# Convolution, LayerNorm and gated FFN on eight cores: zero-padded closing products, the gate chain and the LN2 closing spread out, six output tiles

### Which function is being tuned?

```python
# u: (2, 8192, 4096); the S4 part is one causal convolution along the 4096 channels of each token
y = irfft(rfft(u, n) * rfft(K, n), n)[..., :L] + D[0] * u
x = layernorm(u + y)                                        # LN1, over 4096 features
base  = einsum('bsi,oi->bso', x, W) + b                     # 4096 x 4096
gates = softmax(einsum('bsi,ei->bse', x, Wr))               # 4 experts
proj  = einsum('bsi,eri->bser', x, A)                       # rank 8 each
lora  = einsum('bse,bseo->bso', gates * 2, einsum('bser,eor->bseo', proj, Bm))
out = layernorm(x + base + lora)                            # LN2
```

### What does the change do?

Five things change together. `auxb` and `aux` get 128 rows in place of 34; rows 34 to 127 are set to zero once, and the closing product contracts over all 128. The steps of the first group's chain move to later chunks of the second group (`chain_t1` from chunk 2 to 3, `chain_var` 3 to 4, and so on to `chain_aux` 8 to 11). LN2's closing of pass 0 goes from the end of pass 0's statistics into chunks 4 to 11 of pass 1's first group. Four normalised output tiles are done in chunks 12 to 15 of pass 1's second group, through six output tiles in place of two; the extra four lie in `R`, and the weight ring of pass 1 shrinks from 14 slots to 12 (`NX = 6`). The FFN's first products are put in another order around the second group's chain.

```diff
-        auxb = [sb(f"auxb{i}", [34, 512], BF16) for i in range(2)]
-        aux = sb("aux", [34, 1024], BF16)
+        auxb = [sb(f"auxb{i}", [128, 512], BF16) for i in range(2)]
+        aux = sb("aux", [128, 1024], BF16)
...
-            s = k % (NR + 8)
+            s = k % (NR + NX)
...
             def tail(tb):
                 V.wait_ge(a_l2, 16 + 2 * (tb + 1))
+                if tb == 0:
+                    V.wait_ge(pe_wf, 120)
...
+            for i in range(2):
+                V.memset(auxb[i][:, :], 0.0).then_inc(v_zero, 1)
+            V.memset(aux[:, :], 0.0).then_inc(v_zero, 1)
...
                 for c in range(16):
                     conv(h0, c)
+                    if p == 1 and 4 <= c < 12:
+                        ln2_aggr(0, c - 4)
                 for c in range(16):
                     conv(h1, c)
-                    if c == 3:
+                    if c == 4:
                         chain_var(h0)
-                    elif c == 4:
+                    elif c == 6:
                         chain_logits(h0)
-                    elif c == 5:
+                    elif c == 8:
                         chain_gates(h0)
                     if 4 <= c < 12:
                         centre(h0, c - 4)
+                    elif p == 1 and c >= 12:
+                        normalise(0, c - 12, c - 11)
...
                 if p == 1:
-                    normalise(0, 0)
+                    normalise(0, 4, 8)
...
-                if p == 0:
-                    for tb in range(8):
-                        ln2_aggr(p, tb)
+
+        def out_tile(k):
+
+            if k % 6 < 2:
+                return outf[k % 6][:, :]
+            first = NCH * TT + NX * 2048 + (k % 6 - 2) * 1024
+            return R[:, first:first + 1024].bitcast(F32)
...
-                    if h0 == 2 and 3 <= c < 11:
-                        ln2_scal(0, c - 3)
+                    if h0 == 2 and 5 <= c < 13:
+                        ln2_scal(0, c - 5)
...
-                    elif c == 3:
+                    elif c == 5:
                         chain_sigma(h0)
-                    elif c == 5:
+                    elif c == 7:
                         chain_exp(h0)
-                    elif c == 8:
+                    elif c == 11:
                         chain_aux(h0)
...
-                    elif c == 2:
+                    elif c == 3:
                         chain_t1(h0)
-                    elif c == 7:
+                    elif c == 10:
                         chain_t2(h0)
...
                 stats(h1, 15)
-                T.wait_ge(a_st, 2 * (h1 + 1))
-                ffn(p, 0, 0, (1,))
-                ffn(p, 0, 1, (0, 1))
+                ffn(p, 0, 1, (0,))
                 chain_mean(h1)
                 ffn(p, 0, 1, (2, 3))
                 chain_t1(h1)
+                ffn(p, 0, 0, (1,))
+                ffn(p, 0, 1, (1,))
                 for itg in range(2, 6):
                     ffn(p, 0, itg, first4)
-                for itg in range(3):
+                for itg in range(2):
                     ffn(p, 0, itg, (4, 5, 6))
                 chain_t2(h1)
+                for itg in range(2, 4):
+                    ffn(p, 0, itg, (4, 5, 6))
                 T.wait_ge(a_aux, h1 + 1)
...
-                G.dma_start(out=auxb[os % 2][:, :], in_=AP(abd.ap().tensor, os * 512, [[D4, 34], [1, 512]])).then_inc(
+                G.dma_start(out=auxb[os % 2][0:34, :], in_=AP(abd.ap().tensor, os * 512, [[D4, 34], [1, 512]])).then_inc(
```

More of the change, by code:

```diff
@@ L18 @@
 NR = 6
+NX = 6
 CW = 37
@@ L107, in build_nc @@
         d_w = [sem(f"d_w{i}") for i in range(NR)]
-        d_x = [sem(f"d_x{i}") for i in range(8)]
+        d_x = [sem(f"d_x{i}") for i in range(NX)]
         d_ab = [sem(f"d_ab{i}") for i in range(2)]
-        d_o = [sem(f"d_o{i}") for i in range(2)]
+        d_o = [sem(f"d_o{i}") for i in range(6)]
         d_t = [sem(f"d_t{i}") for i in range(6)]
@@ L118, in build_nc @@
             sem(n) for n in ("a_cv", "a_sq", "a_cs", "a_st", "a_mB", "a_s", "a_e", "a_aux", "a_ev", "a_l2", "a_tn"))
-        (v_r, v_cen, v_var, v_c36, v_lg, v_at, v_id, v_bn, v_l2, v_nb, v_nm, v_tn, v_seq) = (
+        (v_r, v_cen, v_var, v_c36, v_lg, v_at, v_id, v_bn, v_l2, v_nb, v_nm, v_tn, v_zero, v_seq) = (
             sem(n) for n in ("v_r", "v_cen", "v_var", "v_c36", "v_lg", "v_at", "v_id", "v_bn", "v_l2", "v_nb", "v_nm",
-                             "v_tn", "v_seq"))
+                             "v_tn", "v_zero", "v_seq"))
         def rt(h, it, n=1):
@@ L132, in w_at @@
                 return wr, (k % NR) * 2048, d_w[k % NR], 16 * (k // NR + 1)
-            s = k % (NR + 8)
+            s = k % (NR + NX)
             if s < NR:
-                return wr, s * 2048, d_w[s], 16 * ((63 - s) // NR + 1 + k // (NR + 8) + 1)
-            return R, NCH * TT + (s - NR) * 2048, d_x[s - NR], 16 * (k // (NR + 8) + 1)
+                return wr, s * 2048, d_w[s], 16 * ((63 - s) // NR + 1 + k // (NR + NX) + 1)
+            return R, NCH * TT + (s - NR) * 2048, d_x[s - NR], 16 * (k // (NR + NX) + 1)
         mark = {}
@@ L449, in ln2_aggr, with normalise @@
                                        OP.mult, OP.add).then_inc(v_l2, 1)
-            def normalise(p, os):
-                for tb in range(8):
-                    k = 8 * os + tb
+            def normalise(p, first, last):
+                for k in range(first, last):
+                    os, tb = k // 8, k % 8
                     V.wait_ge(a_l2, 16 * p + 2 * (tb + 1))
-                    if k >= 2:
-                        V.wait_ge(d_o[k % 2], 16 * (k // 2))
-                    V.tensor_scalar(outf[k % 2][:, :], scr_of(tb, os), bnagg[:, 2 * tb:2 * tb + 1], rs8[:, tb:tb + 1],
+                    if k >= 6:
+                        V.wait_ge(d_o[k % 6], 16 * (k // 6))
+                    V.tensor_scalar(out_tile(k), scr_of(tb, os), bnagg[:, 2 * tb:2 * tb + 1], rs8[:, tb:tb + 1],
                                     OP.subtract, op1=OP.mult).then_inc(v_nm, 1)
@@ L468, in tail @@
                         V.wait_ge(d_t[k % 6], 16 * (k // 6))
-                    elif k == 0:
-                        V.wait_ge(pe_wf, 120)
                     V.tensor_scalar(tail_out(k), scr[:, tb * D4 + q * 1024:tb * D4 + (q + 1) * 1024],
                                     bnagg[:, 2 * tb:2 * tb + 1], rs8[:, tb:tb + 1], OP.subtract, op1=OP.mult).then_inc(v_tn, 1)
+            for i in range(2):
+                V.memset(auxb[i][:, :], 0.0).then_inc(v_zero, 1)
+            V.memset(aux[:, :], 0.0).then_inc(v_zero, 1)
             V.wait_ge(d_eyeb, 16)
@@ L504, in vector_main @@
                     if p == 1 and os < 7:
-                        normalise(0, os + 1)
+                        normalise(0, 8 * os + 8, 8 * os + 16)
                     for tb in range(8):
@@ L509, in vector_main @@
                             ln2_aggr(p, tb)
+                            if tb == 0:
+                                for i in range(6):
+                                    V.wait_ge(d_o[i], 16 * len(range(i, 64, 6)))
                             tail(tb)
-                if p == 0:
-                    for tb in range(8):
-                        ln2_aggr(p, tb)
+        def out_tile(k):
[3 more added lines that the diff above has]
+            return R[:, first:first + 1024].bitcast(F32)
         def tail_out(k):
-            first = NCH * TT + 4096 + (k % 6) * 2048
+            i = k % 6
+            if i < 2:
+                return wr[:, (4 + i) * 2048:(5 + i) * 2048].bitcast(F32)
+            first = NCH * TT + (i - 2 if i < 4 else i + 2) * 2048
             return R[:, first:first + 2048].bitcast(F32)
@@ L560, in chain_aux @@
                 S.wait_ge(pe_t2, h + 1)
-                S.copy(aux[:, 512 * (h % 2):512 * (h % 2) + 512], ps[7][0:34, :]).then_inc(a_aux, 1)
+                if h == 0:
+                    S.wait_ge(v_zero, 3)
+                S.copy(aux[0:34, 512 * (h % 2):512 * (h % 2) + 512], ps[7][0:34, :]).then_inc(a_aux, 1)
             def ln2_scal(p, tb):
@@ L575, in tail @@
                         S.wait_ge(d_t[k % 6], 16 * (k // 6))
-                    elif k == 1:
-                        S.wait_ge(pe_wf, 120)
                     S.activation(tail_out(k), scr[:, tb * D4 + q * 1024:tb * D4 + (q + 1) * 1024], AF.Identity,
@@ L774, in tensor_main @@
                 chain_t1(h1)
+                ffn(p, 0, 0, (1,))
+                ffn(p, 0, 1, (1,))
                 for itg in range(2, 6):
                     ffn(p, 0, itg, first4)
-                for itg in range(3):
+                for itg in range(2):
                     ffn(p, 0, itg, (4, 5, 6))
                 chain_t2(h1)
+                for itg in range(2, 4):
+                    ffn(p, 0, itg, (4, 5, 6))
                 T.wait_ge(a_aux, h1 + 1)
-                for itg in range(3):
+                for itg in range(4):
                     ffn(p, 0, itg, (7,))
-                for itg in range(3, 6):
+                for itg in range(4, 6):
```

(16 more changed lines are left out.)

### What does the profiler show before the change?

The page is one execution under the profiler, slowest core; times in us unless marked ns, Lnnn a source line. Parts: engine busy times, 40 slices in busy tenths (PEclk is TensorE's granted clock), DMA queues, the critical chain, the costliest instruction groups (busy, mean ns, idle before and its releaser), DMA issues.

```text
span 1209.2 us, 13700 instructions; the slowest of 8 cores (1203.5 to 1209.2 us)
## 1 busy us (share of the span) xinstructions
PE 1146.0 (95%) x5099; PEld 508.5 (42%) x5200; DVE 297.1 (25%) x571; ACT 223.3 (18%) x430; POOL 86.4 (7%) x167
## 2 busy tenths in 40 slices
PE   6798899999999999999989899999999999999996
PEld 5543344444444444444424344434444444444442
DVE  4345631010101010101045555031121212121243
ACT  1265501010101010101036550101010101010143
POOL 3000001000000000000030000100000000000000
PEclk9899999999999999999989999999999999999998
DMA  8994008544454545445169702974738374744077
GB/s 135 171 172 86 1 3 128 81 71 71 71 72 69 81 67 81 70 71 71 18 96 171 119 1 80 179 143 71 148 63 158 68 143 67 146 80 94 1 278 278
DMA packets 37025, 120.09 MB, mean 99 GB/s; under 512 B 4864, under 2 KB 5984, under 8 KB 34912
## 3 DMA queue, kind: packets, MB, share of 16 engines
q0 software_dynamic: 22192, 84.82, 46.6%
q1 hardware_dynamic: 14768, 34.39, 8.0%
HBM read 170.45 MB, written 33.55 MB: 169 GB/s over the span
## 4 chain that ended last, share of the span: by engine, by line
PE 87%; DVE 4%; DMA 3%; issue 3%; ACT 2%; DVEq 0%; ACTq 0%; SPq 0%
PE ps L622 84%; DMA o<-outf 3%; PE ps L276 2%; ACT sq L531 1%; DVE R L381 1%; DVE R L383 0%; DVE R L387 0%; DVE bnbuf L442 0%; DVE outf L457 0%; DVE bnagg L446 0%; ACT sq L529 0%; DVE band L247 0%; DMA small_sb<-small 0%; ACT mB L544 0%; PE ps L706 0%
## 5 line engine op out<-in xcount | busy, mean ns | idle before, releaser
L622 PE MATMUL ps<-wr,R 128*128 128x512 bf16 x2945 | 663.2, 379 | 8.6 <-ACT stat L538 2.9
L622 PEld LDWEIGHTS ps<-wr,R 128*128 128x128 bf16 x3008 | 285.9, 98 | 360.5 <-issue 30.0
L622 PE MATMUL ps<-R 128*128 128x512 bf16 x1067 | 242.4, 381 | 4.1 <-DVE R L438 2.8
L442 DVE BATCH_NORM_STATS2 bnbuf<-scr 128x6 f32<-128x512 bf16 x128 | 88.1, 693 | 589.3 <-ACT scr L612 589.3
L612 ACT CAST scr<-ps 128x512 bf16<-128x512 f32 x128 | 75.0, 586 | 778.0 <-PE ps L622 778.0
L622 PEld LDWEIGHTS ps<-R 128*128 128x128 bf16 x1088 | 104.2, 98 | 132.4 <-issue 12.7
L820 POOL DMA_DIRECT2D wr<-w x94 | 50.0, 539 | 754.8 <-PE ps L622 742.9
L457 DVE TENSOR_SCALAR outf<-scr,bnagg,ln2c 128x512 f32<-128x512 bf16 x64 | 34.0, 545 | 139.3 <-DMA o<-outf 138.2
L381 DVE CAST R<-ps 128x512 bf16<-128x512 f32 x64 | 44.2, 690 | 75.8 <-PE ps L622 73.2
L622 PE MATMUL ps<-R,catb 128*128 128x512 bf16 (+2 forms) x126 | 49.2, 390 | 12.6 <-ACT sq L531 10.4
L529 ACT ACTIVATE sq<-R 128x512 bf16<-128x512 bf16 x64 | 40.3, 630 | 76.5 <-DVE R L383 35.2
(11 more groups left out here) (150 smaller groups left out, 337.0 us busy)
## 6 DMA issues: line engine op xcount, KB each, us to landing
wr<-w POOLq DMA_DIRECT2D x94, 512.0 KB, 5.9
R<-w POOLq DMA_DIRECT2D x34, 512.0 KB, 7.1
R<-u POOLq DMA_DIRECT2D x16, 1024.0 KB, 31.6
o<-outf SPq DMA_DIRECT2D x64, 256.0 KB, 6.0
o<-R SPq DMA_DIRECT2D x32, 512.0 KB, 4.8
auxb<-lora_bias POOLq DMA_DIRECT2D x16, 34.0 KB, 5.4
masks<-levels SPq DMA_DIRECT2D x1, 512.0 KB, 5.2
catb<-cat POOLq DMA_DIRECT2D x1, 296.0 KB, 28.9
```

The costliest lines, as they stand in the source:

```text
L442: V.bn_stats(bnbuf[:, tb * 48 + os * 6:tb * 48 + os * 6 + 6], scr_of(tb, os)).then_inc(v_bn, 1)
L622: return T.matmul(out, lhsT, rhs, start=start, stop=stop)
```

### How long did it take before?

| what | value |
|---|---|
| time, median of three runs | 1209.5 us |
| profiled execution: its own time / span of its slowest core | 1210.26 us / 1209.2 us |
| span of the other cores | 1203.5 to 1208.1 us |
| TensorE (PE) busy | 1146.0 us, 95% of the span |
| VectorE (DVE) / ScalarE (ACT) busy | 297.1 / 223.3 us |
| PE waits for `stat` of ScalarE (L538) | 2.9 us in two waits |
| PE waits for `aux` of ScalarE (L561) | 2.1 us in two waits |
| VectorE before `outf`, waiting for the output transfer | 138.2 us |
| granted TensorE clock, 105 to 120 us | 0.89 |
| granted TensorE clock, 240 to 600 us | 1.00 |
| first / last closing product starts at | 199.1 / 1196.9 us |

### Faster or slower?

Run time went down by 3.9%.

The kernel after the change takes 1161.26 us (median of four runs, 1160.41 to 1162.59) against 1209.5 us for the kernel before. The ratio is 0.9605 with a 95% interval of 0.9586 to 0.9624, so it is faster by about 48 us. In some executions the cores of one die run at a lower granted clock and the time is longer (one of the kernel before took 1433.66 us); the medians and ratios in this document leave these out.

The account below looks back on a forecast made before the run. TensorE, busy for 95% of the span, was taken as the bound. Closings 27, waits 12 and clock 4, less 1 for the memsets, sum to 42 us saved, so 1167 us, 8 times in 10 between 1157 and 1182.

Parts of the forecast that it names:

- The closings: In TensorE's stream, the 34-row product costs 0.21 us extra; with 128 rows all of it goes, 128 times, 27 us.
- The waits: TensorE's waits for squares, mean, identity, sums and aux total 16.9 us; 12 us counted as saved.
- the longest wait for the squares: Between 615 and 630 us, pass 0's LN2 closing holds VectorE: 4.9 us, which fits beside the copies if spread over chunks.
- new short waits: Waits of TensorE expected to stay after the change, so 12 us were counted of 16.9 us.
- The clock behind the waits: TensorE's lowered clock after waits loses 2.1 + 1.65 + 1.65 us; 4 us counted back.
- The prediction's windows: Three 15 us windows, one between 105 and 120 us, with TensorE's clock at 0.86, 0.89 and 0.89.
- The memsets: At the kernel's start, they were claimed to cost about 1 us.
- The output tiles and the weight ring: Six tiles free VectorE, which TensorE hardly waits for; the smaller ring should not matter, 12 slots lying far ahead.
- The wait for the identity: One TensorE wait of 2.8 us, listed among those shortened by other products in between or VectorE free earlier.
- The way to a slower end: LN2 and output work delays VectorE's copies, fewer slots starve the FFN; pass 1 chunks wait about 1.5 us; about 1225 us.

### Why was the prediction right, and which terms were mis-sized?

The prediction was 1167 us (1157 to 1182), and 1161.26 us was measured. The main cause of the gain is the shape of the closing products: with 34 rows put back alone, the kernel took 1187.86 us, 26.6 us more, which is over half of the 48 us. The other terms of the sum were right in kind and too small, all on the same side, so the near hit does not come from errors that cancelled.

**The closings: right in size and reason.** The prediction read from the timeline that a closing of 34 rows and its four neighbours took 1.29 us where five products of one shape take 1.08 us, and counted 128 x 0.21 = 27 us; 26.6 us was measured. The runs show what the price is for. With the 34-row closings put back to back in groups of eight, 30 changes of shape are left of 128, and the stretch from the first convolution product to the last closing rose by 6.1 us in place of 26.6 us. With 96 rows the stretch rose by 0.5 us only (ratio to before 0.9612 against 0.9605). The price is therefore paid where products of 34 rows and of 128 rows meet: there the weight load does not run under the product before. In the kernel before, TensorE's weight loads paused for 0.42 us ahead of each closing, and its load started together with its own product; with 96 rows the load ended before its product started. The Trainium skill, "TensorEngine Tiling (Array Packing)", Key Properties, says that a change of tiling mode drains TensorE, and its section Tiling Modes lists modes of 128, 64 and 32 rows. The 30 idle spells for the 30 groups and single closings agree with such a drain, and 96 rows, which fit none of the smaller modes, had none; that a plain product of 34 rows is run in a smaller mode is not shown by any trace. The same skill's page "TensorE: Matmul & The Clock Gate", Why this matters for your kernels, says that one product of 32 rows takes the time of one of 128; here that held for 34 rows among products of their own shape, 0.22 us apart, and not alone among full ones, where such a product cost 0.43 us.

**The waits: right in kind, too small.** The prediction counted 12 us of waits and 4 us of clock, less 1 us for the memsets, 15 us in all. On core 0 the stretch became 46.7 us shorter, so 20.1 us came from outside the closings. Undoing the spread of LN2's closing alone gave back 7.0 us, undoing the order of the two gate chains and of the first FFN products 13.7 us; with 26.6 us for the closings and -0.5 us for the output tiles this sums to 46.8 us. The term that was mis-sized most is that of the waits. It took only the longest wait for the squares (4.9 us of 10.4 us) and left out the wait of 1.65 us for the squares in each first group's gate chain; then it took off 5 us for new short waits. On core 0 TensorE's waits from the first convolution product on, without the one before it, sum to 22.0 us before (squares 10.4, mean 4.0, sums 2.9, aux 2.1, copies 2.0, carry 0.3, issue 0.3) and 7.5 us after (squares 4.3, copies 2.0, identity 0.6, carry 0.4, issue 0.2): 14.5 us less. (The view gives 1.2 us for issue before; 0.9 us of it, in five places, are products without a record.)

**The clock behind the waits: right in kind, too small.** The other 5.6 us are, by subtraction, products that had run at half the clock after a wait. The timeline agrees: on core 0 of the kernel before, the granted clock is 0.50 for 3.4 us behind each of the two waits for the mean and for 6.8 us at the longest one for the squares, and the products in these stretches start up to 0.43 us apart in place of 0.22 us, which adds up to about 6.0 us. The prediction's windows gave 5.4 us, of which it counted 4; they left out the window from 630 to 645 us, where the granted clock was 0.92, and counted as lost some time in which TensorE was waiting anyway.

**The memsets: too large.** They are 1.9 us of VectorE's time (0.485, 0.485 and 0.912 us) and were counted as 1 us. From the first convolution product to the first product of the statistics core 0 needed 4.5 us before and 4.7 us after, so 0.2 us at most.

**The output tiles and the weight ring.** That the smaller ring would not matter was right: PE has no wait for weights after the change. With two tiles, 14 slots and the old place of the normalising the kernel took 1161.58 us: the tiles brought nothing that can be measured beside the other parts. They even added a wait of 0.6 us: one of the tiles is normalised right before VectorE adds the identity to the first weights of pass 1. In the run with two tiles this wait is absent, and the stretch was 0.5 us shorter. The wait for the identity (2.8 us) that the prediction put among its savings occurred in the profile of before on two cores of eight, the slowest among them. On that core the stretch was 4.9 us longer than on core 0, of which this wait and 3.4 us at half the clock behind it make about 4.5 us. In the run with two tiles no core waited for an identity in pass 1, and core 1 missed the long wait by 1.0 us. Whether the six tiles or the other parts remove it stays open.

**The way to a slower end** that was named, VectorE falling behind the chunks of pass 1 and weights arriving late, did not happen: PE's longest wait for squares was 0.4 us, and it had none for weights.

### What carries over to other kernels?

Look for the odd shape in a dense stream of products: two neighbours in a timeline, compared by their starts, show its price where busy shares and mean durations do not (387 against 379 ns per product, but 0.21 us lost). Fill the contraction with zero rows to the shape of its neighbours, or put the odd products back to back, which recovered about three quarters of the gain here (20.5 of 26.6 us). A short wait of TensorE in the middle of a dense stretch can cost more than its length (2.02 us of waiting, then 3.4 us at half the clock, which cost another 1.7 us), so give VectorE's and ScalarE's small steps whole chunks of other products to run under.

### What did the runs show that I had not expected?

- 96 rows were as good as 128 within 0.5 us, 34 were not: zeros were not needed for the last 32 rows. Where between 34 and 96 rows the price begins was not tried.
- A wait of 2.02 us for the mean was followed by products at half the clock (0.43 us apart, 1.2 in place of 2.4 GHz) on seven of the eight cores before the change; on core 2, after the same 2.02 us wait, the granted clock from 103 to 115 us stayed at 1.00, against 0.86 on the others; after the same wait in pass 1 it fell there too. What decides it is open.
- The effects of the four separately undone parts, measured on core 0 between two fixed products, add up to the whole within 0.1 us. That is closer than on other cores: in the mean of the eight they add up to 47.0 of 47.4 us, on core 6 to 47.0 of 51.6 us, where the wait for the identity is missing from the sum. The medians of the slowest core (26.6 + 8.3 + 14.7 + 0.3 = 49.9 us against 48.2 us) carry about 2 us of scatter, most likely from the start of the first convolution product, which lies anywhere between 48.7 and 55.1 us.
